# Row and column of an expert tile in one register load, keys in pieces, values and third keys earlier

### What is the reference?

```python
x = x + _L0_xattn_ref(_layernorm(x), ctx, ctx, ...)   # retention, 2 heads
x = x + _L0_ffn_ref(_layernorm(x), ...)               # 16 experts of width 176, 6 of 16 for each token
x = x + _L1_xattn_ref(_layernorm(x), ctx, ctx)        # 16 heads of 16, causal softmax
x = x + _L1_ffn_ref(_layernorm(x), ...)               # 4 of 16 experts, plus a shared expert of width 352

# an expert layer
...
    for e in range(E):
        a = _swiglu(xt @ expert_up_w[e].T)
        out = out + cw[:, e:e + 1] * (a @ expert_down_w[e].T)
# the second attention
...
    scores = jnp.einsum('bhqd,bhkd->bhqk', qh, kh) / math.sqrt(hd)
    attn = jax.nn.softmax(scores, axis=-1)   # masked to the causal part first
    out = jnp.einsum('bhqk,bhkd->bhqd', attn, vh)
```

### What was edited?

- The table that DVE writes has its four numbers of a tile side by side. SyncE reads row and column with one load of two registers, and PE and POOL read the third and fourth number at new places.
- The keys of attention tiles 0 and 1 are loaded in four pieces of 256 KB each, asked for after expert tiles 54, 56, 58, 60 and 78, 80, 82, 84, in place of one load of 1 MB each.
- Block 0's values go to a buffer of their own, in four pieces asked for after expert tiles 34, 36, 38 and 40.
- The keys of attention tile 2 are asked for before the wait for all scatter-adds in place of after it.
- The weights of the shared expert are asked for at attention tile 7 in place of 5, behind a wait for block 0's products with the values, whose buffer they overwrite; splitting them moves from attention tiles 6 to 9 to 9 to 12.

```diff
--- before.py
+++ after.py
@@ -73,6 +73,8 @@
 WALL = E * WEXP
 QUARTER = WEXP // 4
 QUARTERS = 4 * E
+OWN_TABLE = "tables_rest keeps it within these bounds for every tile"
+PIECES = 4
 EARLY_EXPERTS = 5
 BEFORE = 4 * EARLY_EXPERTS, 12
 C_BASE, C_STEP, C_ROW, C_TILE, C_TOKEN = 0, E, 2 * E, 2 * E + NT, 2 * E + NT + 1
@@ -117,6 +119,7 @@
         row_buf = at("row_buf", [P, NT, ROW], h_at + 4 * BLK)
         raw_at = h_at + 4 * BLK + NT * ROW
         w_raw = at("w_raw", [P, RAW, WCOLS], raw_at)
+        vals_early = at("vals_early", [P, B // NBLK, PAIRS, VW], L_AT + WALL - (NT - TPB) * D)
         xT_last = at("xT_last", [P, TPB, DK, P], raw_at)
         xg = at("xg", [P, XG, D], L_AT + WALL)
         experts = arena
@@ -363,7 +366,7 @@
 
         def keys_loaded(t):
 
-            return 16 if t < 4 else 16 * (t // 2)
+            return 16 * PIECES if t < 2 else 16 if t < 4 else 16 * (t // 2 + (PIECES - 1) * (1 - t % 2))
 
         keys_ahead = at("keys_ahead", [P, 2, key_width], L_AT)
 
@@ -448,9 +451,11 @@
                     sp.wait_ge(xt_done, i - XG + 1)
                 if i >= META:
                     sp.wait_ge(ys_out[i % YS], 16 * ((i - META) // YS + 1))
-                c = i - FIRST[layer]
-                at = sp.value_load(ids[0:1, P + c:P + c + 1], min_val=0, max_val=DUMMY)
-                col = sp.value_load(ids[0:1, 2 * P + c:2 * P + c + 1], min_val=D, max_val=ROW - 2)
+                c = 4 * (i - FIRST[layer])
+                _, (at, col) = nc.values_load_multi_w_load_instructions(
+                    ids[0:1, c:c + 2], engines=(mybir.EngineType.SP,), skip_runtime_bounds_check_because=OWN_TABLE)
+                at = nc.s_assert_within(at, 0, DUMMY, skip_runtime_bounds_check_because=OWN_TABLE)
+                col = nc.s_assert_within(col, D, ROW - 2, skip_runtime_bounds_check_because=OWN_TABLE)
                 sp.dma_start(xg[:, i % XG, :], region_d[layer][bass.ds(at, P), 0:D]).then_inc(xg_in[i % XG], 16)
                 sp.dma_start(meta[:, i % META, :], region_d[layer][bass.ds(at, P), bass.ds(col, 2)]) \
                     .then_inc(xg_in[i % XG], 16)
@@ -463,6 +468,19 @@
                 if t > 3:
                     sp.wait_ge(s_done, 2 * t - 7 if t < 6 else t - 1)
                 sp.dma_start(keys_at(t), keys_d[t]).then_inc(keys_in[key_slot(t)], 16)
+
+            def load_values(b):
+                n = B // NBLK
+                sp.dma_start(vals[:, n * b:n * (b + 1)], vals_d[b]).then_inc(vals_in[1], 16)
+
+            def load_values_piece(n):
+                part = slice(B // NBLK // PIECES * n, B // NBLK // PIECES * (n + 1))
+                sp.dma_start(vals_early[:, part], vals_d[0].rearrange("p (b i w) -> p b i w", i=PAIRS, w=VW)[:, part]) \
+                    .then_inc(vals_in[0], 16)
+
+            def load_keys_piece(t, n):
+                cols = slice(key_width // PIECES * n, key_width // PIECES * (n + 1))
+                sp.dma_start(keys_at(t)[:, cols], keys_d[t, :, cols]).then_inc(keys_in[key_slot(t)], 16)
 
             send_pads(0)
             for j in range(1, NBLK):
@@ -473,16 +491,14 @@
             sp.wait_ge(ids_ready, 1)
             for i in range(FIRST[0], FIRST[1]):
                 load_rows(0, i)
-                if i == 54:
+                if i in (34, 36, 38, 40):
+                    load_values_piece((i - 34) // 2)
+                if i in (54, 56, 58, 60):
                     sp.wait_ge(ey_done, 48)
-                    load_keys(0)
-                if i == 78:
+                    load_keys_piece(0, (i - 54) // 2)
+                if i in (78, 80, 82, 84):
                     sp.wait_ge(ey_done, 72)
-                    load_keys(1)
-
-            def load_values(b):
-                n = B // NBLK
-                sp.dma_start(vals[:, n * b:n * (b + 1)], vals_d[b]).then_inc(vals_in[min(b, 1)], 16)
+                    load_keys_piece(1, (i - 78) // 2)
 
             def load_sums(t):
                 u, row = (t - TPB) % RING, slice(P * (t - TPB), P * (t - TPB + 1))
@@ -492,20 +508,18 @@
                     sp.dma_start(sums[:, u, n - 1, :], sums_d[n][row, :]).then_inc(sums_in[u % (RING // 2)], 16)
 
             sp.wait_ge(ey_done, TILES[0])
+            load_keys(2)
             all_scattered(FIRST[1])
-            for t in range(TPB, TPB + 2):
+            for t in range(TPB, 2 * TPB):
                 load_sums(t)
-            load_values(0)
-            for t in range(TPB + 2, 2 * TPB):
-                load_sums(t)
-            load_keys(2)
             load_keys(3)
             load_keys(4)
             for t in range(8, 11):
                 load_sums(t)
             for t in range(5, NT):
                 load_keys(t)
-                if t == 5:
+                if t == 7:
+                    sp.wait_ge(pv_done, TPB)
                     for m in range(SHARED_SLABS):
                         sp.dma_start(w_raw[:, m, :], w1_d[m]).then_inc(slab_in, 16)
                 if t - 4 < NBLK:
@@ -620,7 +634,7 @@
                 c = i - FIRST[layer]
                 landed = None
                 if c >= 2 and i >= 2 + YS:
-                    landed = pool.value_load(ids[0:1, 3 * P + c:3 * P + c + 1], min_val=16,
+                    landed = pool.value_load(ids[0:1, 4 * c + 3:4 * c + 4], min_val=16,
                                              max_val=16 * ((i - 2) // YS + 1))
                 pool.wait_ge(ey_evac, i + 1)
                 pool.wait_ge(xg_in[i % XG], 32 * (i // XG + 1))
@@ -662,8 +676,8 @@
                 pool.tensor_tensor(sc, sc, mx, ALU.subtract).then_inc(shifted, 1)
                 if t >= 2:
                     add_attention(t - 2)
-                if t in (8, 9):
-                    split_slab(t - 8)
+                if t in (11, 12):
+                    split_slab(t - 11)
                 if t >= NT - 2:
                     send_rows(3, 0, 2 * (t - NT + 2), 2 * (t - NT + 2) + 2)
             for t in range(NT - 2, NT):
@@ -877,8 +891,8 @@
                             normalise(3, TPB * j + t)
                     if m in (1, 2):
                         high(3, TPB * j + 2 * (m - 1) + 1)
-                if i in (6, 7):
-                    slab_high(i - 6)
+                if i in (9, 10):
+                    slab_high(i - 9)
             act.wait_ge(att_norm, NT)
             slab_high(2)
             router_exp(3, 2)
@@ -1152,18 +1166,19 @@
                 dve.tensor_tensor(lines[:, 3:4], lines[:, 3:4], places[:, C_LANDED + layer:C_LANDED + layer + 1], ALU.add)
                 chain(dve.tensor_scalar(expert_at, expert_at, E - 1.0, None, ALU.min))
                 chain(dve.tensor_scalar(row_at, row_at, float(P), -float(DUMMY), ALU.mult, ALU.add))
-                dve.tensor_scalar(lines[:, 0:1], expert_at, float(WEXP), None, ALU.mult)
-                chain(dve.tensor_scalar(lines[:, 2:3], expert_at, 2.0, float(D), ALU.mult, ALU.add))
+                dve.tensor_scalar(lines[:, 2:3], expert_at, float(WEXP), None, ALU.mult)
+                chain(dve.tensor_scalar(lines[:, 1:2], expert_at, 2.0, float(D), ALU.mult, ALU.add))
                 chain(dve.tensor_scalar(lines_odd, valid_at, -1.0, places[:, C_ODD:C_ODD + 1], ALU.add, ALU.mult))
-                dve.tensor_tensor(lines[:, 2:3], lines[:, 2:3], lines_odd, ALU.add)
+                dve.tensor_tensor(lines[:, 1:2], lines[:, 1:2], lines_odd, ALU.add)
                 chain(dve.scalar_tensor_tensor(out=row_at, in0=expert_at, scalar=float(REGION), in1=row_at,
                                                op0=ALU.mult, op1=ALU.add))
                 chain(dve.tensor_tensor(row_at, row_at, valid_at, ALU.mult))
-                dve.tensor_scalar(lines[:, 1:2], row_at, float(DUMMY), None, ALU.add).then_inc(lines_ready, 1)
+                dve.tensor_scalar(lines[:, 0:1], row_at, float(DUMMY), None, ALU.add).then_inc(lines_ready, 1)
 
             def copy_ids(layer):
                 dve.wait_ge(lines_done, layer + 1)
-                dve.tensor_copy(ids[0:1, 0:4 * P], bank[5][0:1, 0:4 * P]).then_inc(ids_ready, 1)
+                dve.tensor_copy(ids[0:1, 0:4 * P].rearrange("p (t c) -> p c t", c=4),
+                                bank[5][0:1, 0:4 * P].rearrange("p (c t) -> p c t", c=4)).then_inc(ids_ready, 1)
 
             def add_sum(n):
                 through = STEPS + SHARED_SLABS * n
@@ -1634,7 +1649,7 @@
                         if i - first < E:
                             pe.wait_ge(e_split, QUARTERS * layer + 4 * (i - first + 1))
                         c = i - first
-                        at[i] = pe.value_load(ids[0:1, c:c + 1], min_val=0, max_val=(E - 1) * WEXP)
+                        at[i] = pe.value_load(ids[0:1, 4 * c + 2:4 * c + 3], min_val=0, max_val=(E - 1) * WEXP)
                         for k in range(DK):
                             part = slice(P * k, P * (k + 1))
                             cols = bass.ds(at[i] + 2 * HID * k, 2 * HID)
@@ -1708,7 +1723,7 @@
                 if i >= 2:
                     j = i - 2
```

(4 more changed lines are left out.)

### What did one profiled run look like?

One profiled execution on the slowest core, in us unless ns is written; L12 is line 12 of the kernel. 1 busy time (PEld: TensorE's weight loads), 2 busy tenths in 40 slices (PEclk: granted clock), 3 DMA queues, 4 the chain that ended last, 5 costly groups with the idle time before them and its releaser, 6 DMA issues. The chain is left out here.

```text
span 911.2 us, 20652 instructions
## 1 busy us (share of the span) xinstructions
PE 757.1 (83%) x5066; PEld 636.1 (70%) x5085; DVE 517.9 (57%) x1373; ACT 441.6 (48%) x1058; POOL 521.0 (57%) x495
## 2 busy tenths in 40 slices
PE   5987789999689989899949887679787899999970
PEld 2665668878578889798815454467676799988860
DVE  5374756898475534354436767536547754544434
ACT  3145365555475645465533544234137765555540
POOL 2096547777166666566633553667752567666660
PEclk9997879999799999999977998959799999999995
DMA  9900047987267667777777743229643677766758
GB/s 298 314 26 24 24 138 272 311 309 275 83 101 114 103 107 117 137 120 142 111 229 274 276 139 100 93 101 407 261 151 71 94 111 119 112 109 109 118 70 282
DMA packets 117598, 144.73 MB, mean 159 GB/s; under 512 B 34768, under 2 KB 101968, under 8 KB 114896
## 3 DMA queue, kind: packets, MB, share of 16 engines
q1 hardware_dynamic: 87056, 101.58, 35.7%
q0 software_dynamic: 30432, 41.83, 26.2%
HBM read 93.16 MB, written 57.31 MB: 165 GB/s over the span
## 5 line engine op out<-in xcount | busy, mean ns | idle before, releaser
L633 POOL DMA_INDIRECT sums<-ys,meta x87 | 135.0, 1552 | 96.2 <-ACT ys L849 53.8
L633 POOL DMA_INDIRECT last<-ys,meta x79 | 123.3, 1561 | 88.6 <-ACT ys L849 72.9
L609 POOL DMA_INDIRECT region<-row_buf,place_idx x136 | 139.8, 1028 | 41.0 <-issue 40.7
L1375 PE MATMUL psum<-experts_hi,xTe_hi 128*128 x332 | 124.3, 375 | 19.1 <-issue 12.9
L1236 DVE TENSOR_TENSOR xTe_lo<-psum,xTe_hi 128x256 fp32r<-128x256 f32 x166 | 70.3, 424 | 113.0 <-ACT xTe_hi L829 112.8
L1376 PE MATMUL psum<-arena,xTe_hi 128*128 x332 | 108.7, 327 | 0.0
L1377 PE MATMUL psum<-experts_hi,xTe_lo 128*128 x332 | 108.7, 327 | 0.0
L1375 PE MATMUL psum<-experts_hi,hTe_hi 88*128 x332 | 108.3, 326 | 0.2
L849 ACT ACTIVATE ys<-psum,meta 128x256 f32<-128x256 f32 x166 | 78.7, 474 | 57.2 <-PE psum L1377 55.2
L834 ACT ACTIVATE work<-psum 128x176 f32<-128x176 f32 x166 | 52.7, 318 | 95.1 <-PE psum L1377 93.2
L1247 DVE TENSOR_TENSOR work<-work,psum 128x176 f32<-128x176 f32 x166 | 55.8, 336 | 72.9 <-ACT work L834 72.7
(11 more groups left out here) (273 smaller groups left out, 1823.1 us busy)
## 6 DMA issues: line engine op xcount, KB each, us to landing
xg<-region SPq DMA_DIRECT2D x166, 128.0 KB
arena<-in_wexp SPq DMA_DIRECT2D x32, 608.0 KB, 5.7
arena<-in_keys SPq DMA_DIRECT2D x14, 1024.0 KB, 5.2
w_raw<-in_w SPq DMA_DIRECT2D x25, 384.0 KB, 5.9
region<-xn SPq DMA_DIRECT2D x32, 144.0 KB
arena<-in_vals SPq DMA_DIRECT2D x4, 1088.0 KB, 8.7
arena<-last SPq DMA_DIRECT2D x8, 512.0 KB, 7.5
meta<-region SPq DMA_DIRECT2D x166, 1.0 KB
```

The lines of the kernel that those rows point to most:

```text
L609: pool.indirect_dma_start(region_d[layer], bass.IndirectOffsetOnAxis(ap=place_idx[:, t, k:k + 1], axis=0), row_buf[:, t, :], None).then_in ...
L633: pool.indirect_dma_start(by_parity[layer], bass.IndirectOffsetOnAxis(ap=meta[:, i % META, 0:1].bitcast(U32), axis=0), ys[:, i % YS, :], N ...
L1375: pe.matmul(out, a[0], b[0], start=start, stop=False)
```

### What were the times without the change?

| | before |
|---|---|
| median of 3 runs | 911.26 us |
| the profiled execution, own time | 913.04 us |
| its span in the profile | 911.2 us |
| PE busy | 757.1 us (83%) |
| PE weight loads (PEld) | 636.1 us (70%) |
| DVE busy | 517.9 us (57%) |
| ACT busy | 441.6 us (48%) |
| POOL busy | 521.0 us (57%) |
| moved by DMA | 144.73 MB, mean 159 GB/s |

### Faster or slower?

The kernel now needs 3.1% less time.

The changed kernel took 883.13 us (median of 4 runs, 881.14 to 890.00) against 911.23 us before (median of 4, 911.18 to 913.84). The ratio is 0.9685, with a 95% interval of 0.9626 to 0.9744. The profiled execution is the longest of the four, 890.0 us with a span of 888.2 us.

The account below looks back on a forecast made before the run. The prediction took SyncE's row-load queue, slower than TensorE, to bound the expert stages. Gains of 21 + 8 + 1 = 30 us gave 881 us, set to 883 for other limits, with a range of 871 to 899.

Parts of the forecast that it names:

- The queue that feeds TensorE is the slower of the two: Expert stages, both layers: SyncE issues a tile's load every 2.22 us, TensorE steps in 2.12, so hiccups are never made up.
- both were one lateness: Expert stages: 18.2 us of waits for row and column loads and 12.9 us of "issue" are largely the same lateness.
- One register load less brings the period to 1.6 or 1.7 us: SyncE's row loads: dropping one of two register loads shortens its 2.22 us period to 1.6 or 1.7 us.
- The size of the expert tiles' gain: Expert stages, both layers: four row buffers absorb hiccups, taking back 21 of 31.1 us of TensorE waits.
- The longest wait, 6.2 us, is the 1 MB of keys: Row loads: keys loaded 1 MB at once cause the longest wait, 6.2 us; pieces remove it, counted within the 21.
- The third keys give back 8 of 9 us: Between the stages: asking for third keys when the last down product ends gives back 8 of TensorE's 9.02 us wait.
- The shared slabs leave the values' way; 1 us net: Block 1's values: their 3.10 us wait mostly goes, but slabs now stand ahead of the ninth keys; 1 us net gain.
- 2 off for other limits that take over in the expert tiles: Expert tiles: evacuations or scatters may take over as limits, so the forecast is 883 us instead of 881.

### Why was the prediction right, and where its steps were wrong?

The changed kernel took 883.13 us against 911.23, 0.9685 of it (0.9626 to 0.9744). The forecast was 883 us. The direction, the main place and the total were right. Several of the steps under it were not, and their errors cancelled: that the forecast came within 0.2 us is luck.

**The main cause.** SyncE hands out one tile of rows for each expert tile, and its own instructions took 2.17 to 2.22 us each time, a little more than the 2.13 us that TensorE needs. So TensorE was held to SyncE's pace, and no hiccup was ever made up. The change brought SyncE's period down to 1.52 us. What shortened it is above all that the register loads no longer test their values against bounds, which takes 0.54 to 0.56 us from a period; that two reads became one takes 0.10 to 0.11. A test is register operations of 147 ns and an assert of 18 ns, with gaps, twice for each tile. With the two tested loads put back and all else kept, the kernel took 908.99 us, 0.9979 of before (0.9944 to 1.0014), so that 26 of the 28 us were gone. In the kernel before, dropping the two tests and nothing else gave 889.89 us, 0.9737 of before (0.9683 to 0.979), 21 us less.

What counts is the crossing of TensorE's 2.13 us, not the size of the saving. The changed kernel with both tests and only the reads merged had a shortest period of 2.08 us and took 888.56 us, 20.4 us less than with both tested loads at 2.17. With neither test it took 5 to 9 us less again. So either saving alone gives most of the gain.

**"The queue that feeds TensorE is the slower of the two": right.** After the change SyncE waited for TensorE at 124 of 166 row loads, before at 17. TensorE's waits for rows fell from 18.2 to 6.7 us and the "issue" behind late rows from 12.9 to 4.3, which fits the reading that both were one lateness. The values that were added to layer 0's tiles cost no wait for rows: the two waits that are left both stand at its start. What asking for them early gained, no run shows.

**"One register load less brings the period to 1.6 or 1.7 us": the period was about right, its reason was not.** I gave the whole saving, some 0.6 us, to the load that goes. Two reads of 0.27 us became one of 0.47, which saves little: with two reads and no tests the period was 1.63 us and the kernel took 879.99 us, no slower than the changed one. With one read and both tests, which is the step as I predicted it, the period was 2.08 us and not 1.6 or 1.7; that was still just short enough for most of the gain. The Trainium skill, page "Runtime: NRT & Kernel Launch", section "Instruction fetch mechanics", puts a register load (TENSOR_LOAD) at about 200 ns for each register. The page speaks of loads from HBM, and here they are from SBUF. This case agrees with that figure for what a second register adds, 0.469 less 0.272 us by the medians; the first costs 0.27. The diff showed that the tests were skipped, and the trace of before had each instruction of the line apart; the step that failed is that I costed the line as a whole.

**The size of the expert tiles' gain: 21 us forecast, 30.2 in the traces.** Layer 0's tiles went from 213.5 to 193.2 us and layer 1's from 187.7 to 177.7. The term was sized by the waits that the rows named, 31.1 us, less a discount. I think that two things lie beside those waits. A queue that is 0.04 to 0.09 us slower for each of 166 tiles costs 7 to 15 us, in gaps too small for a wait to be listed. And behind a wait TensorE ran at its lower clock: the granted clock was 0.91 of full speed between 320 and 340 us before, with a wait of 1.62 us in it. At the lower of its two levels (1.2 of 2.4 GHz) TensorE spent 16.9 us of the two layers' tiles before and 6.9 us after; at half speed, 10 us less of it is worth some 5 us, an estimate. No run parts the queue's share from the clock's.

**"The longest wait, 6.2 us, is the 1 MB of keys": wrong.** It stands at 237.28 us, ahead of layer 0's first tile, where the first rows must land, and it is still there after the change, 5.99 us. What the keys did before is 2.70 us at 377.06 and 0.79 at 371.19. I had a total, a count and a longest, and gave the longest a place that nothing showed. With whole keys in the otherwise changed kernel the time was 886.09 us and layer 0's tiles took 196.4 us in place of 193.2: about 3 us for the pieces, by the trace.

**"The third keys give back 8 of 9 us": half of it.** The 9.02 us wait vanished, and the third tile's scores came only 3.9 us sooner after the last row transposes. A wait that is removed is worth no more than the distance to the next one. Here the next was a softmax on GpSimd, behind the last scatter-adds, and those were delayed by the very keys that were asked for early: one landing held GpSimd back for 3.94 us. With the third keys late again the scatters had landed 3.0 us earlier, and still the third scores were 3.5 us later; so the early request pays, by less than its wait. It can pay in full: in the two kernels with early third keys whose row loads kept their tests, no landing took GpSimd more than 1.2 us, and the third scores came 9.3 us sooner than before. Why the collision stayed away there isn't shown.

**"The shared slabs leave the values' way; 1 us net": wrong in sign.** The first product of block 1 waits for the values of blocks 1, 2 and 3 together, since they share a semaphore. The slabs moved from ahead of block 1's values to just ahead of block 3's, behind a wait for block 0's products. SyncE spent 1.8 us in that wait and 1.3 us on issuing the slabs, so it asked for block 3's values that much later, and TensorE's wait went from 3.10 to 5.96 us. With the slabs issued behind block 3's values it was 3.05 us. So the slabs had not been in the way before, and their 1.15 MB was not what hurt after: from their issue block 3's values landed after 8.7 us before, after 8.5 us with the slabs just ahead, and after 8.7 us with the slabs behind.

From the third scores to layer 1's first rows the attention took 8.5 us longer than before in the profiled executions, a loss that the forecast had nowhere. The wait for the values is 2.9 us of that. Another 2.3 us lies between the scores of tiles 12 and 13, 13.9 us in place of 11.6: it is there in every run that splits the slabs at tiles 9 to 12 (13.9 to 14.2 us), and not in the two where they are split at 6 to 9. The rest isn't explained. With only the tests dropped, and the attention's loads as before, the same stretch was already 4.4 us longer than before; whether that comes with faster expert tiles or is spread between executions, no run shows.

**Sum.** Forecast: 21 + 8 + 1 = 30 us, and 2 off for other limits that take over in the expert tiles. None did: TensorE's own 2.13 us became the step there, and SyncE waited for it. In the traces: 30.2 + 3.9 - 8.5 - 2.6 (start and end) = 23.0 us, with a changed execution that was 7 us above its median. Why executions of one kernel spread by so much stays open: those of before lay between 905.2 and 918.1 us over all chips and times, those of the changed one between 878.1 and 890.0, with a fifth that is not in its median. In the profiles of the changed kernel and its variants the first rows of layer 0 alone were transposed anywhere between 233.4 and 238.1 us.

### What carries over to other kernels?

When a sequencer feeds TensorE tile by tile, compare its own period with TensorE's and list the instructions of that period one by one: a bounds test of a register can cost as much as the read. The gain comes where the feeder's period crosses its consumer's: from 2.17 to 2.08 us, against TensorE's 2.13, it was 20.4 us, and from there to 1.63 another 8.6. Before crediting a removed wait, find the wait behind it and what else shares the queue, and before crediting a moved load, see which loads the same semaphore counts, and what the issuing engine waits for between them.

### What did the runs show of the hardware that I had not expected?

- A register read from SBUF by SyncE took 0.27 us for one register and 0.47 us for two in one instruction. The bounds test of one register took some 0.27 us from start to start, though its instructions last 147 and 18 ns.
- A load of 1 MB, issued 1.3 us ahead of a scatter-add that accumulates in DRAM, stretched GpSimd's wait for a landing from 0.7 to 3.9 us, although the two are in different queues. It did so in four kernels, where it was issued 1.0 to 1.5 us ahead of one, and not in two others, at 1.0 and 1.1 us; what parts them isn't shown.
- Three loads of 384 KB, issued just ahead of the 1.1 MB of values in the same queue, did not make these land later from their own issue: 8.5 us, against 8.7 without them. What delayed the values was the time in which SyncE waited and issued, 3.1 us.
